# A transformer stream in another order: TensorE's 64-row work gathered into two stretches per step

**Profile.** How to read it: one execution, slowest core, us unless ns; L and a number is a source line. 1 busy time by engine, 2 the same in 40 slices (tenths; PEclk the granted TensorE clock), 3 DMA queues, 4 the chain that set the end, 5 groups by cost and what they waited for, 6 DMA issues and landing times. The chain is left out here.

```text
span 3536.2 us, 176243 instructions
## 1 busy us (share of the span) xinstructions
PE 3248.6 (92%) x74420; PEld 2386.2 (67%) x74420; DVE 2652.7 (75%) x4448; ACT 2632.4 (74%) x4161; POOL 2967.4 (84%) x1763
## 2 busy tenths in 40 slices
PE   3770689999999999999999999999999999999994
PEld 1550467777777777777777777777777777777773
DVE  6565567777777777777777777777777777777776
ACT  3442378888888888888888888888888888888874
POOL 0321589999999999999999999999999999999991
PEclk8565799999999999999999999999999999999996
DMA  0004011111211111211111211112111111111111
GB/s 27 2 4 159 15 50 36 30 36 32 61 46 30 36 30 36 71 33 35 30 36 37 67 32 33 35 30 51 54 36 32 33 35 52 36 30 36 33 33 55
DMA packets 97447, 139.93 MB, mean 40 GB/s; under 512 B 31985, under 2 KB 41585, under 8 KB 96113
## 3 DMA queue, kind: packets, MB, share of 16 engines
q1 hardware_dynamic: 91680, 133.70, 14.9%
q10 hardware_dynamic: 5712, 5.49, 0.5%
HBM read 30.82 MB, written 4.19 MB: 10 GB/s over the span
## 5 line engine op out<-in xcount | busy, mean ns | idle before, releaser
L498 PE MATMUL R<-wqkv,xt 128*128 (+1 forms) x2304 | 1111.9, 606 | 12.8 <-POOL xt L799 6.6
L498 PEld LDWEIGHTS R<-wqkv,xt 128*128 128x128 f32 x2304 | 395.2, 191 | 310.2 <-issue 283.4
L813 POOL TENSOR_TENSOR rotated_k<-normed_k,scaled_tables 128x1024 f32<-128x1024 f32 x192 | 455.3, 2371 | 117.9 <-DVE normed_k L728 117.9
L810 POOL TENSOR_TENSOR rotated_q<-normed_q,scaled_tables 128x1024 f32<-128x1024 f32 x192 | 454.5, 2367 | 39.1 <-DVE normed_q L728 17.9
L817 POOL TENSOR_TENSOR rotated_q<-rotated_q,normed_q 128x1024 f32<-128x1024 f32 x192 | 453.5, 2362 | 15.0
L821 POOL TENSOR_TENSOR rotated_k<-rotated_k,normed_k 128x1024 f32<-128x1024 f32 x192 | 452.6, 2357 | 15.0
L815 POOL TENSOR_TENSOR normed_q<-normed_q,scaled_tables 128x1024 f32<-128x1024 f32 x192 | 454.7, 2368 | 0.0
L819 POOL TENSOR_TENSOR normed_k<-normed_k,scaled_tables 128x1024 f32<-128x1024 f32 x192 | 453.7, 2363 | 0.0
L551 PEld LDWEIGHTS b<-attn_out_t,wo 128*128 128x128 f32 x3072 | 374.4, 192 | 90.9 <-issue 90.9
L551 PE MATMUL b<-attn_out_t,wo 128*128 128x128 f32 x3072 | 375.5, 276 | 0.3 <-issue 0.3
L698 ACT ACTIVATE attn_out_t<-R 128x1024 f32<-128x1024 f32 x192 | 197.0, 1026 | 230.0 <-PE R L510 230.0
(11 more groups left out here) (275 smaller groups left out, 6888.2 us busy)
## 6 DMA issues: line engine op xcount, KB each, us to landing
values_ring<-values_raw SPq DMA_DIRECT2D x1536, 64.0 KB, 2.0
wqkv<-in_Wqkv SPq DMA_DIRECT2D x6, 1536.0 KB, 7.0
wo<-in_Wo SPq DMA_DIRECT2D x6, 512.0 KB, 4.0
keys_t<-in_zeros SPq DMA_DIRECT2D x5, 512.0 KB, 3.9
w<-in_W ACTq DMA_DIRECT2D x1, 2304.0 KB, 13.3
Y<-in_hidden SPq DMA_DIRECT2D x1, 2048.0 KB, 7.4
memory_res<-in_hidden SPq DMA_DIRECT2D x8, 256.0 KB, 2.8
x_mid<-Y SPq DMA_DIRECT2D x8, 256.0 KB, 2.0
```

The lines of the kernel that those rows point to most:

```text
L498: mm = pe.matmul(region[:, 512 * h:512 * h + 512], x_tile[:, par, :], wf[:, bass.ds(o, 512)], start=True, stop=True)
L810: pool.tensor_tensor(Q4(rotated_q[:, :]), swapped(normed_q[:, :]), table(1), ALU.mult).then_inc(s["q_sin"], 1)
L813: pool.tensor_tensor(Q4(rotated_k[:, :]), swapped(normed_k[:, :]), table(3), ALU.mult).then_inc(s["k_sin"], 1)
```

**Timings so far.**

| | before |
|---|---|
| device time, median of 3 | 3540.05 us (3538.33 to 3546.07) |
| profiled execution, its time and its span | 3538.09 us, 3536.2 us |
| TensorE matmul busy | 3248.6 us (92%) |
| GpSimd busy | 2967.4 us (84%) |
| VectorE busy | 2652.7 us (75%) |
| ScalarE busy | 2632.4 us (74%) |

**Task.**

```python
q, k, v = jnp.split(shift_tokens(x) @ Wqkv, 3, -1)
q, k = l2norm(q) * q_scale, l2norm(k) * k_scale
q = q * cos * scale + rotate_half(q) * sin * scale
k = k * cos * inv + rotate_half(k) * sin * inv
...
sim = jnp.where(mask, -jnp.finfo(sim.dtype).max, sim)
attn = jax.nn.softmax(sim, -1)
out = jnp.einsum('bhwij,bhwje->bhwie', attn, bv2)
x = out.transpose(0, 2, 1, 3).reshape(b, n, INNER) @ Wo + x
xn = (x - mu) / jnp.sqrt(var + 1e-05) * g + bln
a, gate = jnp.split(xn @ W1 + b1, 2, -1)
x = a * jax.nn.gelu(gate, approximate=False) @ W2 + b2 + x
```

**Change tried.** TensorE's list is put in another order. The old order, with the 64-row work in brackets, is: query projection, [transposes of attention], w2, [transposes of queries], key projection, wo, [transposes of keys], gate, [transposes of probabilities, scores, values product], centring, value projection, hidden, variance. The new one is: wo, [transposes of probabilities, transposes of queries], w2, gate, [transposes of keys, values product, scores, transposes of attention], centring, query projection, hidden, variance, key projection, value projection. Tiles are one step older in the attention and the feed-forward, regions are dealt out anew (queries and values product in R0, keys and scores in R4, all other transposes and the values in R2, feed-forward in b6, w2 and centring in b7), and the lists of ScalarE and VectorE follow. On GpSimd an operation that needs the result of the one before it is, but for one pair, moved so that another stands between, and the scaled tables have two slots. The DMA issues are in another order with the same transfers.

```diff
...
+            def free(l, *users):
+                for name, t in users:
+                    if here(t, l):
+                        wait(pe, name, t, l)
+                        return
             def body(n, par, l=None):
-                if here(n, l):
-                    pe.wait_ge(wqkv_in, loaded(n))
-                    wait(pe, "x_copied", n, l)
-                    wait(pe, "attn_normed", n - 3, l)
-                    if not here(n - 3, l):
-                        wait(pe, "q_normed", n - 1, l)
-                    project(n, par, 0, R4, "queries_made")
+                if here(n - 4, l):
...
+                    transposes(R2, probs[:, :, :, :].rearrange("p c a k -> p (c a k)"), "probs_transposed")
+                if here(n - 2, l):
+                    free(l, ("q_normed", n - 1), ("attn_normed", n - 4))
+                    wait(pe, "q_rotated", n - 2, l)
+                    transposes(R0, rotated_q, "q_transposed")
...
+                if here(n - 6, l):
...
+                if here(n - 5, l):
...
+                        mm = pe.matmul(b6[:, c * P:(c + 1) * P], w1_now[:, (HC + c) * P:(HC + c + 1) * P], normed_mid[:, :],
...
+                    wait(pe, "k_rotated", n - 2, l)
+                    free(l, ("probs_in_sbuf", n - 3), ("values_in_sbuf", n - 1))
+                    transposes(R2, rotated_k, "k_transposed")
+                if here(n - 3, l):
+                    wait(pe, "probs_in_sbuf", n - 3, l)
...
+                if here(n - 2, l):
...
+                    free(l, ("k_normed", n - 1), ("maxima_subtracted", n - 3))
+                    wait(pe, "q_in_sbuf", n - 2, l)
+                    wait(pe, "k_in_sbuf", n - 2, l)
...
+                        pe.matmul(R4[:, a * HS:(a + 1) * HS], spreadb[q, :], mask[q, :], start=True, stop=False, skip_group_check=True)
...
+                    free(l, ("k_in_sbuf", n - 2), ("probs_in_sbuf", n - 3))
+                    wait(pe, "attn_normed", n - 3, l)
+                    transposes(R2, attn_out, "attn_transposed")
...
+                    pe.matmul(b7[:, 0:P], center[:, :], MS[:, :, bass.ds(window(n - 4) * WIN, WIN)],
...
+                    pe.wait_ge(wqkv_in, loaded(n))
+                    wait(pe, "x_copied", n, l)
+                    free(l, ("attn_normed", n - 3), ("q_in_sbuf", n - 2), ("q_normed", n - 1))
+                    project(n, par, 0, R0, "queries_made")
...
+                if here(n - 4, l):
+                    free(l, ("attn_in_sbuf", n - 3), ("variance_logged", n - 5))
+                    wait(pe, "mid_squared", n - 4, l)
+                    pe.matmul(R2[:, 0:P], ones[:, :], centred_squares[:, :], start=True, stop=True).then_inc(s["variance_made"], 1)
+                if here(n, l):
+                    free(l, ("maxima_subtracted", n - 2), ("k_normed", n - 1))
+                    project(n, par, 1, R4, "keys_made")
+                    free(l, ("variance_logged", n - 4), ("attn_in_sbuf", n - 3), ("k_in_sbuf", n - 2), ("values_in_sbuf", n - 1))
+                    project(n, par, 2, R2, "values_made")
...
+                    act.activation(halves(probs_t[:, :, :]), banks(R2[:, :]), ACT.Copy).then_inc(s["probs_in_sbuf"], 1)
+                if here(n - 1, l):
+                    wait(act, "q_transposed", n - 1, l)
+                    wait(act, "scores_made", n - 2, l)
+                    act.activation(halves(queries_t[:, :, :]), banks(R0[:, :]), ACT.Copy).then_inc(s["q_in_sbuf"], 1)
+                if here(n, l):
+                    rnorm(n, l, k_clamped, "k_sums_clamped", k_log, "k_logged", k_rnorm, "k_normed", "k_rnorm_ready")
+                if here(n - 1, l):
+                    wait(act, "k_transposed", n - 1, l)
+                    wait(act, "scores_made", n - 2, l)
+                    act.activation(halves(keys_t[:, 1 - par, :, :]), banks(R2[:, :]), ACT.Copy).then_inc(s["k_in_sbuf"], 1)
...
+                if here(n, l):
+                    normed(n, l, R4, k_rnorm, "k_rnorm_ready", normed_k, "k_rotated", "k_normed")
+                if here(n - 2, l):
...
+                t, tp = n - 1, 1 - par
                 if here(n, l):
+                    wait(pool, "values_made", n - 2, l)
                     pool.wait_ge(s["x_ready"], n + 1)
-                    wait(pool, "values_made", n - 2, l)
                     pool.tensor_copy(tokens(x_tile[:, par, :]), XS[:, :, bass.ds(window(n) * WIN, WIN)]).then_inc(s["x_copied"], 1)
-                t = n - 1
                 if here(t, l):
...
+                    wait(pool, "k_transposed", t - 1, l)
                     wait(pool, "k_normed", t, l)
-                    wait(pool, "k_transposed", t - 1, l)
-                    pool.tensor_tensor(Q4(rotated_k[:, :]), swapped(normed_k[:, :]), table(3), ALU.mult).then_inc(s["k_sin"], 1)
-                    wait(pool, "q_sin", t, l)
-                    pool.tensor_tensor(Q4(normed_q[:, :]), Q4(normed_q[:, :]), table(0), ALU.mult).then_inc(s["q_cos"], 1)
+                    pool.tensor_tensor(Q4(rotated_k[:, :]), swapped(normed_k[:, :]), table(tp, 3), ALU.mult).then_inc(s["k_sin"], 1)
                     wait(pool, "q_cos", t, l)
                     pool.tensor_tensor(rotated_q[:, :], rotated_q[:, :], normed_q[:, :], ALU.add).then_inc(s["q_rotated"], 1)
                     wait(pool, "k_sin", t, l)
-                    pool.tensor_tensor(Q4(normed_k[:, :]), Q4(normed_k[:, :]), table(2), ALU.mult).then_inc(s["k_cos"], 1)
+                    pool.tensor_tensor(Q4(normed_k[:, :]), Q4(normed_k[:, :]), table(tp, 2), ALU.mult).then_inc(s["k_cos"], 1)
+                if here(n, l):
+                    w = window(n)
+                    pool.tensor_tensor(scaled_tables[:, par, :].rearrange("p (c s d) -> p c s d", s=2, d=HALF),
...
+                if here(t, l):
                     wait(pool, "k_cos", t, l)
                     pool.tensor_tensor(rotated_k[:, :], rotated_k[:, :], normed_k[:, :], ALU.add).then_inc(s["k_rotated"], 1)
+                if here(n, l):
+                    wait(pool, "tables_scaled", n, l)
+                    wait(pool, "q_transposed", n - 1, l)
+                    wait(pool, "q_normed", n, l)
+                    pool.tensor_tensor(Q4(rotated_q[:, :]), swapped(normed_q[:, :]), table(par, 1), ALU.mult).then_inc(s["q_sin"], 1)
+                    wait(pool, "q_sin", n, l)
+                    pool.tensor_tensor(Q4(normed_q[:, :]), Q4(normed_q[:, :]), table(par, 0), ALU.mult).then_inc(s["q_cos"], 1)
```

More of the change, by code:

```diff
@@ new lines, in body @@
+            def body(n, par, l=None):
+                if here(n - 4, l):
+                    pe.wait_ge(wo_in, loaded(n - 4))
+                    free(l, ("activations_made", n - 6))
+                    wait(pe, "attn_in_sbuf", n - 4, l)
+                    for p in range(PAIRS):
+                        mm = pe.matmul(b6[:, 384:512], wo[:, p * DIM:(p + 1) * DIM], attn_out_t[:, p, :],
+                                       start=(p == 0), stop=(p == PAIRS - 1))
+                    mm.then_inc(s["attn_projected"], 1)
+                if here(n - 3, l):
+                    free(l, ("values_in_sbuf", n - 1), ("variance_logged", n - 5), ("attn_in_sbuf", n - 4))
+                    wait(pe, "exps_made", n - 3, l)
+                    transposes(R2, probs[:, :, :, :].rearrange("p c a k -> p (c a k)"), "probs_transposed")
[4 more added lines that the diff above has]
+                if here(n - 6, l):
+                    pe.wait_ge(w2_in, loaded(n - 6))
+                    wait(pe, "activations_made", n - 6, l)
+                    if here(n - 5, l):
+                        wait(pe, "mid_normed", n - 5, l)
+                    else:
+                        pe.wait_ge(s["x_ready"], n - 7 + NW + 1)
@@ L534, in body @@
                     mm.then_inc(s["ffn_projected"], 1)
[L535 to L562, removed]
+                if here(n - 5, l):
+                    pe.wait_ge(s["w1_in"], loaded(n - 5))
+                    wait(pe, "mid_normed", n - 5, l)
+                    free(l, ("mid_added", n - 4), ("activations_made", n - 6))
                     for c in range(HC):
-                        mm = pe.matmul(b7[:, c * P:(c + 1) * P], w1_now[:, (HC + c) * P:(HC + c + 1) * P], normed_mid[:, :],
+                        mm = pe.matmul(b6[:, c * P:(c + 1) * P], w1_now[:, (HC + c) * P:(HC + c + 1) * P], normed_mid[:, :],
                                        start=True, stop=True)
@@ L567, in body @@
                 if here(n - 2, l):
[L568 to L596, removed]
+                    wait(pe, "k_rotated", n - 2, l)
[3 more added lines that the diff above has]
+                    wait(pe, "probs_in_sbuf", n - 3, l)
+                    pe.wait_ge(s["values_by_key"], (n - 2) * (16 * 2 * B))
+                    free(l, ("q_in_sbuf", n - 2), ("q_normed", n - 1), ("attn_normed", n - 4))
                     pe.sem_inc(s["attn_issued"], 1)
@@ L603, in body @@
                                 t = slice(b * WIN, (b + 1) * WIN)
```

(188 more changed lines are left out.)

52 lines of the change are left out of this document (13 added, 39 removed).

**Forecast.** TensorE, busy 498.85 of 500 us, was taken to bound the loop. Saving 0.56 us per step over 192 steps gives 107 us, taken as 95 for possibly cheaper entries and a deeper tail: 3445 us, range 3400 to 3500.

**Effect.** Change in run time: +0.24%.

The changed kernel takes 3547.99 us (median of nine runs, 3546.18 to 3551.7) against 3540.05 us: ratio 1.0024, 95% interval [1.0015, 1.0034]. It is slower by 8 us (0.24%) where 95 us less were forecast.

The account below looks back on a forecast made before the run.

Parts of the forecast that it names:

- 95 us less: Whole kernel: the saving forecast, taken from 107 us over 192 steps; predicted time 3445 us, faster given 0.86.
- TensorE bounds the loop, and only its own sequence counts: Steady loop: TensorE busy 498.85 of 500 us, so only shortening its sequence helps; GpSimd allows at most about 5%.
- The price of a stretch of 64-row work: TensorE's order: entering and leaving a 64-row stretch costs 0.28 us for the pair; four stretches per step become two.
- the cost of entering: Six 128-row matmuls on TensorE take 0.86 us ahead of 64-row work, 0.67 ahead of 128-row work: about 0.19 us.
- the cost of leaving: A 16-part transpose on TensorE takes 0.64 us ahead of 128-row work, 0.55 ahead of 64-row work: about 0.09 us.
- 0.56: TensorE's step: us saved per step by having two 64-row stretches in place of four, over 192 steps 107 us.
- Waits of 0.1 us or so per step, not more: At the scores, thin slack behind the keys' copy out of PSUM (1.03 us, queued on ScalarE) costs about 0.1 us.
- The strongest way to the other side: Around the scores ScalarE or VectorE wait for each other, TensorE stalls 0.7 us per step: near 3567 us; slower given 0.10.
- The deeper tail: End of the kernel: the tail has one stage more, a reason for taking 95 us; no size of its own.
- 107: Whole loop: us saved over 192 steps at 0.56 us per step, before being lowered to 95 us.

**Why the prediction was wrong.**

**The main cause of the outcome.** The regrouping saved 0.40 us of TensorE's time per step, 76 us over 192 steps, and TensorE gave nearly all of it back inside the same step. The 128 short score matmuls took 0.24 us more, 0.21 of it because the sync engine's eight transfers of the values are now issued while they run. Another 0.14 us went because two waits with register arithmetic now stand where they show. The step took 15.88 us after 15.87 before, and a pipeline one step deeper added 12.7 us at the end of the profiled execution. With the transfers held until the scores were done the changed kernel took 3504.0 us instead of 3548.0, with the register waits at the top of the step 3514.3, with both 3478.1, and its steady step was then 15.38 us.

**TensorE bounds the loop, and only its own sequence counts: right.** With the transfers held back and the register waits moved, the step fell by half a microsecond; TensorE was then busy 497.09 of 500 us and GpSimd, with the same work per step, 482.18.

**The price of a stretch of 64-row work, taken as 0.28 us for entry and exit together, was too high: 0.20.** The 0.19 us called the cost of entering came from six matmuls that had 64-row work on both sides, so it already held both boundaries, about 0.10 each (0.67 us with none, 0.76 to 0.77 with one, 0.87 with two). The 0.09 us called the cost of leaving was read off the transposes, which take 0.64 us ahead of 128-row work and 0.55 ahead of 64-row work with weights of the same shape; but those of the keys take the same 0.64 us ahead of the 64-row values product, whose weights are 64x32. Three of the four groups of transposes stood ahead of weights of another shape before, and three do after, so little could be saved there: 0.05 us. When the transposes of the keys were put back between w2 and gate, as a third stretch, these two groups took 0.195 us more, and the kernel 32.5 us more. So the saving was 0.40 us per step for two stretches and not 0.56. By itself this would have put the forecast at about 3464 us, before the deeper tail. The Trainium skill, "TensorEngine Tiling (Array Packing)", Key Properties, says that changing the tiling mode drains TensorE. The traces agree as far as they go: ahead of 64x32 weights the transposes, with 64x128, take the same 0.64 us as ahead of 128 rows. Counted by the shape of the weights, the step had nine changes before and has eight after, so their number alone does not give the saving.

**"Waits of 0.1 us or so per step, not more" is the step that failed: 0.38 us were lost, and in another place.** The prediction feared that TensorE would wait for ScalarE and VectorE around the scores; there no loss was found. The loss was in TensorE's own instructions around the same scores, 0.24 and 0.14 us. What the new order releases on the sync engine, and where TensorE's own register work comes to stand, had no term in the sum. The strongest way to the other side, a kernel near 3567 us because TensorE stalls for ScalarE and VectorE, had the direction right by a mechanism that did not occur.

**The deeper tail was named but not priced by itself:** it was one reason to take 95 us in place of 107, and it cost 12.7 us in the profiled execution, more than the 8 us between the medians.

**What stays open.** Eight tiny transfers (512 bytes each) issued beside the scores slowed them from 1.42 to 1.60 us, one of 512 KB to 1.45: the cost goes with the number of issues, not with the bytes. Through what an issue reaches TensorE (descriptors, semaphore updates, the supply of instructions) no run here tells. The 0.5 us ahead of the mask are filled by three register operations in TensorE's sequencer records, which points to the arithmetic and not to a late semaphore; no run took the arithmetic away and left the waits. The last 0.03 us of the scores and 0.04 us that the query projection lost have no cause that is shown.

**What to carry to other kernels.**

When operations are put in another order on a saturated engine, look at what their semaphores release on the other queues: eight transfers that ran beside projections before, where the value projection took 1.72 us, cost 0.21 us beside 128 short matmuls. Price a boundary from groups that differ on one side only, and check the sum by a group that differs on both. Waits whose values are worked out from a loop register showed in full behind a burst of 128 short matmuls (0.5 us) and not at all behind two projections, so look for such a place. It must not lie too early: with the waits at the top of the step and the transfers held back, TensorE stood some 3 us at each layer change, in the one shown for a mask that had not landed.

**What was not expected of the hardware.**

Each of the sync engine's transfer issues took about 0.62 us of its queue, whether for 512 bytes or 64 KB (eight in 4.96 and 5.03 us), and two to three of them fall within the scores. That makes a little under 0.1 us of TensorE's time each, an estimate from the 0.21 us that came back when the transfers were held. The two register waits cost about 0.5 us behind 128 short matmuls, 0.24 behind 16 transposes (before), and nothing visible behind two projections: from the start of the key projection to wo's start it is 3.44 us with and without them, but for the layer changes.
